# Inputs of a macaron block normalised and turned one sequence at a time, with attention's last store waited for in the block behind it

**Trace summary.** The page is one execution under the profiler, slowest core; times in us unless marked ns, Lnnn a source line. Parts: engine busy times, 40 slices in busy tenths (PEclk is TensorE's granted clock), DMA queues, the critical chain, the costliest instruction groups (busy, mean ns, idle before and its releaser), DMA issues. The chain is left out here.

```text
span 3606.7 us, 73830 instructions
## 1 busy us (share of the span) xinstructions
PE 3437.2 (95%) x20391; PEld 1477.3 (41%) x20391; DVE 3121.7 (87%) x5376; ACT 2571.2 (71%) x5307; POOL 708.9 (20%) x1200
## 2 busy tenths in 40 slices
PE   6999999999999994999999997899999999999997
PEld 3333333333333332555555554333333333333332
DVE  5898989999989886788888887899898999999986
ACT  3777777777777773666666665577777777777774
POOL 1010110111101001544545443011111111110111
PEclk7899999999999997999999999799999999999998
DMA  5333343333433332222212122433333433334332
GB/s 118 67 73 74 70 76 70 76 75 71 76 70 75 71 76 82 51 48 49 49 48 50 48 50 53 71 76 74 72 72 73 75 74 74 72 72 75 71 73 56
DMA packets 209105, 247.47 MB, mean 69 GB/s; under 512 B 33610, under 2 KB 116062, under 8 KB 208990
## 3 DMA queue, kind: packets, MB, share of 16 engines
q1 hardware_dynamic: 208990, 246.07, 34.1%
HBM read 49.98 MB, written 8.27 MB: 16 GB/s over the span
## 5 line engine op out<-in xcount | busy, mean ns | idle before, releaser
L740 DVE TENSOR_REDUCE ffn_neg_max<-ffn_score 128x2 f32<-128x1024 f32 x1536 | 1834.2, 1210 | 181.3 <-PE ffn_score L555 165.3
L655 ACT ACTIVATE ffn_probs<-ffn_shifted 128x512 f32<-128x512 f32 x3072 | 1666.0, 597 | 439.4 <-PE ffn_shifted L571 433.8
L555 PE MATMUL ffn_score<-ffn_keys,ffn_queries 48*128 48x512 f32 x3072 | 1216.0, 466 | 9.2 <-DVE ffn_neg_max L740 7.5
L571 PE MATMUL ffn_shifted<-ffn_queries,ffn_keys 50*128 50x512 f32 x3072 | 1209.3, 464 | 7.7 <-DMA ffn_queries<-ffn_neg_rows 6.1
L555 PEld LDWEIGHTS ffn_score<-ffn_keys,ffn_queries 48*128 48x128 f32 x3072 | 506.6, 188 | 1006.7 <-issue 752.0
L585 PE MATMUL ffn_mix<-ffn_probs,ffn_values 128*32 128x512 f32 x6144 | 826.1, 610 | 0.0
L571 PEld LDWEIGHTS ffn_shifted<-ffn_queries,ffn_keys 50*128 50x128 f32 x3072 | 500.1, 187 | 117.9 <-ACT ffn_probs L655 106.8
L889 POOL TENSOR_TENSOR ffn_neg_parts<-ffn_neg_max,ffn_zero 128x8 fp32r<-128x8 f32 x384 | 76.8, 200 | 2281.2 <-DVE ffn_neg_max L740 2281.2
L776 DVE STREAM_TRANSPOSE ffn_neg_rows<-ffn_neg_parts 32x32 f32<-32x32 f32 x1536 | 304.7, 198 | 19.8 <-POOL ffn_neg_parts L891 1.2
L1563 DVE TENSOR_REDUCE a_neg_max<-a_score 128x2 f32<-128x256 f32 (+3 forms) x256 | 202.9, 817 | 95.3 <-PE a_score L1318 95.3
L1474 ACT ACTIVATE a_probs<-a_score,a_neg_max 128x128 f32<-128x128 f32 (+3 forms) x512 | 265.6, 538 | 22.9 <-DVE a_neg_max L1563 21.8
(11 more groups left out here) (140 smaller groups left out, 3527.8 us busy)
## 6 DMA issues: line engine op xcount, KB each, us to landing
ffn_queries<-ffn_q_parts SPq DMA_DIRECT2D x576, 128.0 KB, 3.8
ffn_keys<-ffn_k_parts SPq DMA_DIRECT2D x576, 128.0 KB, 3.8
a_q_swap<-a_q_raw SPq DMA_DIRECT2D x256, 64.0 KB, 2.0
a_k_swap<-a_k_raw SPq DMA_DIRECT2D x256, 64.0 KB, 2.0
ffn_w_qk<-folded_weights SPq DMA_DIRECT2D x96, 129.0 KB, 2.1
ffn_w_node<-folded_weights SPq DMA_DIRECT2D x96, 128.5 KB, 3.3
ffn_w_v<-folded_weights SPq DMA_DIRECT2D x96, 64.0 KB, 3.3
ffn_queries<-ffn_neg_rows SPq DMA_DIRECT2D x384, 8.0 KB
```

The source lines that it names most:

```text
L555: mm = pe.matmul(score_bank[i], q[rows, j % 4, i * P:(i + 1) * P].bitcast(F32R), k[rows, j % 4, :].bitcast(F32R), start=True, stop=True)
L571: pe.matmul(shifted_bank[i % 2][:, :], k[rows, h % 4, i * P:(i + 1) * P].bitcast(F32R), q[rows, h % 4, :].bitcast(F32R), start=True, stop= ...
L655: act.activation(probs[g][:, h % 4, i, :], shifted_bank[i % 2][:, :], ACT.Exp).then_inc(exp_done, 1)
L740: dve.tensor_reduce(neg_max[u % 2][:, col:col + 2], score_pair[p][:, :].rearrange("p (c k) -> p c k", c=2), AX.X, ALU.max, negate=True).th ...
```

**Timings so far.**

- median of 3 timed runs: 3598.98 us (3593.33 to 3604.62)
- profiled execution, its own time: 3608.47 us
- its span in the trace: 3606.7 us
- mean granted TensorE clock: 0.967
- TensorE matmul busy: 3437.2 us (95%)
- VectorE busy: 3121.7 us (87%)
- ScalarE busy: 2571.2 us (71%)
- GpSimd busy: 708.9 us (20%)
- maxima (L740), 1536 of them: 1834.2 us, 1210 ns each

**Task.**

```python
def layernorm(x):                                # eps 1e-5
    return (x - mean(x)) / sqrt(var(x) + eps)

def ffn(inputs):                                 # [8, 512, 128]; six cells, each an 8-head attention, head size 16
    nodes = {-1: inputs}; lind = 0
    for c in range(6):
        nsrc = min(c + 1, 5); snode = c - nsrc
        eq, ek, ev = lind + nsrc - 1, lind, lind + nsrc // 2
        q = ew[c, 0] * (nodes[c - 1] @ We[eq] + be[eq])
        k = ew[c, 1] * (nodes[snode] @ We[ek] + be[ek])
        v = ew[c, 2] * (nodes[snode + nsrc // 2] @ We[ev] + be[ev])
        nodes[c] = act_w[c] * mha(q, k, v, Wq[c], Wk[c], Wv[c], Wo[c]) + q
        lind += nsrc
    return layernorm_1e6(nodes[5]) * ln_g + ln_b

x = x + 0.5 * ffn(layernorm(x))                  # first macaron half, weights We, Wq, ...
x = x + attention(layernorm(x))                  # 16 causal heads of size 64, rotary embedding
x = x + 0.5 * ffn(layernorm(x))                  # second macaron half, same weights
```

**Patch.** A macaron half normalises and turns the first group stream by stream: only stream 0 before the first body, streams 1 to 3 inside the bodies t = -2 and t = -1 (`first_turns`). The first two key products are written to the bank of the mixing, which nothing uses yet. The second group is measured in body t = -1 and behind it, and normalised and turned inside the body of step 0 (`second_turns`), again through the mixing's bank; the halving of gain and offset also moves there. Attention waits at its end for all stores but the last; the next macaron half waits for that one ahead of its loads of sequences 4 to 7.

```diff
@@ -299,7 +299,7 @@
...
-def ffn(nc, name, sems, x_in, x_out, ln_g, ln_b, folded, first_group, groups, raw_weights=None):
+def ffn(nc, name, sems, x_in, x_out, ln_g, ln_b, folded, first_group, groups, raw_weights=None, last_stored=None):
@@ -474,6 +474,18 @@
...
+        first_turns = {(-2, JOB_TURN_0): 1, (-1, 0): 2, (-1, JOB_TURN_0): 3}
+        second_turns = {(0, 2 + s): STREAMS + s for s in range(STREAMS)}
+        def first_keys(t):
+            return t is not None and t < 0
+        def k_bank(t):
+            return mix_bank if first_keys(t) else work_bank
@@ -529,15 +541,23 @@
...
                 if j == JOB_K and runs(t, 2):
-                    claim_work()
-                    pe.matmul(work_bank[:, :], w_qk[step.par][:, 0:P], nodes[:, after.node(k_slot), :],
+                    if first_keys(t):
+                        wait(pe, k_hi, after, ta, 1, 0)
+                        wait(pe, k_left, after, ta, 1, 0)
+                        pe.wait_ge(in_ready, half_norm(t + 2))
+                    else:
+                        claim_work()
+                    pe.matmul(k_bank(t)[:, :], w_qk[step.par][:, 0:P], nodes[:, after.node(k_slot), :],
                               start=True, stop=True).then_inc(k_product, 1)
-                    to_work((k_hi, after, ta, 1, 1), (k_left, after, ta, 1, 1))
+                    if not first_keys(t):
+                        to_work((k_hi, after, ta, 1, 1), (k_left, after, ta, 1, 1))
                 if j == JOB_Q and runs(t, 2):
...
                         pe.wait_ge(in_placed, passes * STREAMS + (between + 2 - STEPS) + 1)
+                    if t is not None and t + 2 < STREAMS:
+                        pe.wait_ge(in_ready, half_norm(t + 2))
                     wait(pe, node_ready, after, ta, 1, 1 - STREAMS)
@@ -577,6 +597,8 @@
...
                 g, c = divmod(n, 4)
+                if t == 1 and n == 0:
+                    pe.wait_ge(in_ready, half_norm(2 * STREAMS - 1))
                 if c == 0:
@@ -592,6 +614,8 @@
...
                 for j in range(8):
+                    if (t, j) in first_turns:
+                        turn_in(first_turns[t, j], score_bank[first_turns[t, j]])
                     for i in range(CH):
@@ -602,6 +626,14 @@
...
                     mix(step, t, j)
+                    if (t, j) in second_turns:
+                        n = second_turns[t, j]
+                        if n == STREAMS:
+                            pe.wait_ge(k_hi, passes * 2 * STEPS + 2)
+                            pe.wait_ge(k_left, passes * 2 * STEPS + 2)
+                        else:
+                            pe.wait_ge(in_ready, half_norm(n - 1))
+                        turn_in(n, mix_bank)
                     if t == STEPS and j == 3:
@@ -617,27 +649,22 @@
...
-            def inputs(group):
-                for s in range(STREAMS):
-                    pe.wait_ge(in_normed, half_norm(group * STREAMS + s))
-                    src = second_tokens[s] if group else tokens[s][:, :, :]
-                    for c in range(CH):
-                        mm = pe.transpose(score_bank[s][:, c * P:(c + 1) * P], src[:, c, :], ident[:, :])
-                    mm.then_inc(in_turned, 1)
-            def second_inputs():
+            def turn_in(n, turned):
+                pe.wait_ge(in_normed, half_norm(n))
+                src = tokens[n][:, :, :] if n < STREAMS else second_tokens[n - STREAMS]
+                for c in range(CH):
+                    mm = pe.transpose(turned[:, c * P:(c + 1) * P], src[:, c, :], ident[:, :])
+                mm.then_inc(in_turned, 1)
+            def first_scores():
                 pe.wait_ge(in_ready, half_norm(STREAMS - 1))
-                inputs(1)
-                pe.wait_ge(in_ready, half_norm(2 * STREAMS - 1))
                 pe.wait_ge(ones_ready, 6)
...
                 fold.tensor(pe)
-            inputs(0)
-            pe.wait_ge(in_ready, half_norm(STREAMS - 1))
+            turn_in(0, score_bank[0])
             to_work()
-            steps(pe, body, second_inputs)
+            steps(pe, body, first_scores)
             pe.wait_ge(node_ready, (last_group + 1) * STEPS)
@@ -689,43 +716,49 @@
...
                             wait(act, qk_placed[half][step.par], after, ta, QK_DMAS, 0, Step.half_count)
-                        act.activation(parts[step.par][:, 0, :], work_bank[:, :], ACT.Identity,
-                                       bias=w_qk[step.par][:, col:col + 1]).then_inc(hi, 1)
+                        act.activation(parts[step.par][:, 0, :], (k_bank(t) if jj == JOB_K else work_bank)[:, :],
+                                       ACT.Identity, bias=w_qk[step.par][:, col:col + 1]).then_inc(hi, 1)
             def body(step, t, between=None):
-                if t == -1:
-                    spreads(STREAMS, 0)
                 for j in range(8):
+                    if (t, j) in first_turns:
+                        take_in(first_turns[t, j], score_bank[first_turns[t, j]])
                     mixed_out(step, t, j)
...
                             work(step, t, j)
+                    if (t, j) in second_turns:
+                        take_in(second_turns[t, j], mix_bank)
                     if t == STEPS and j == JOB_NODE_CTX:
-                        spreads(2 * STREAMS, 1)
+                        spreads(range(2 * STREAMS, 3 * STREAMS), 1)
...
-            def spreads(first, eps_col):
-                for n in range(first, first + STREAMS):
+            def spreads(rows, eps_col):
+                for n in rows:
                     act.wait_ge(moments_done, norm(n))
...
-            def inputs(group):
-                for s in range(STREAMS):
-                    act.wait_ge(in_turned, half_norm(group * STREAMS + s))
-                    dst = nodes[:, s * SLOTS, :] if group == 0 else tokens[s][:, :, :].rearrange("p c n -> p (c n)")
-                    act.activation(dst, score_bank[s], ACT.Copy).then_inc(in_ready, 1)
+            def take_in(n, turned):
+                act.wait_ge(in_turned, half_norm(n))
+                dst = nodes[:, n * SLOTS, :] if n < STREAMS \
+                    else tokens[n - STREAMS][:, :, :].rearrange("p c n -> p (c n)")
+                act.activation(dst, turned[:, :], ACT.Copy).then_inc(in_ready, 1)
             act.wait_ge(consts_ready, 2)
-            spreads(0, 0)
             if fold is not None:
+                spreads(range(STREAMS), 0)
                 fold.scalar(act)
-            inputs(0)
-            steps(act, body, lambda: inputs(1))
-            spreads(3 * STREAMS, 1)
+                take_in(0, score_bank[0])
+            else:
+                spreads((0, 1), 0)
+                take_in(0, score_bank[0])
+                spreads((2, 3), 0)
+            steps(act, body, lambda: spreads(range(STREAMS, 2 * STREAMS), 0))
+            spreads(range(3 * STREAMS, 4 * STREAMS), 1)
@@ -760,7 +793,8 @@
...
                         wait(dve, hi, after, ta, 1, 1)
-                        dve.scalar_tensor_tensor(out=parts[step.par][:, 1, :], in0=work_bank[:, :],
+                        dve.scalar_tensor_tensor(out=parts[step.par][:, 1, :],
+                                                 in0=(k_bank(t) if jj == JOB_K else work_bank)[:, :],
                                                  scalar=w_qk[step.par][:, col:col + 1],
@@ -778,8 +812,10 @@
...
-            second_at = {(-2, JOB_Q): lambda: input_moments(1, (0, 1)), (-2, JOB_K): lambda: input_moments(1, (2, 3)),
-                         (-1, JOB_Q): lambda: normed(1, (0, 1)), (-1, JOB_K): lambda: normed(1, (2,))}
+            second_at = {(-2, JOB_K): lambda: normed(0, (3,)), (-1, JOB_Q): lambda: input_moments(1, (0,)),
+                         (-1, JOB_K): lambda: input_moments(1, (1,)), (0, 1): lambda: normed(1, (0,)),
+                         (0, 2): lambda: normed(1, (1,)), (0, 3): lambda: normed(1, (2,)),
+                         (0, 4): lambda: normed(1, (3,)), (0, 5): lambda: halves()}
@@ -860,18 +896,19 @@
...
-            def second_inputs():
-                normed(1, (3,))
+            def halves():
                 dve.wait_ge(const_loaded, 32)
...
-            input_moments(0, range(STREAMS))
-            normed(0, range(STREAMS))
+            input_moments(0, (0, 1))
+            normed(0, (0, 1))
+            input_moments(0, (2, 3))
+            normed(0, (2,))
             if fold is not None:
                 fold.vector(dve)
-            steps(dve, body, second_inputs)
+            steps(dve, body, lambda: input_moments(1, (2, 3)))
             out_moments(1)
@@ -916,6 +953,8 @@
...
                             pool.wait_ge(in_placed, passes * STREAMS + (between + 1 - STEPS) + 1)
+                        if ta is not None and ta < STREAMS:
+                            pool.wait_ge(in_ready, half_norm(ta))
                         pool.tensor_tensor(out=v_source[after.par][:, :], in0=nodes[:, after.node(v_slot), :],
@@ -934,7 +973,6 @@
...
```

(14 more changed lines are left out.)

**Outcome.** New time over old: 1.0019, so close to no change.

The change made the kernel slower by 0.19%: 3606.57 us median (3596.66 to 3616.16, 20 executions) against 3598.61 us median (3592.17 to 3614.86, 20 executions), ratio 1.0019 with a 95% interval of 1.0010 to 1.0028.

A forecast was written before the change was run, and what follows sets the result against it. Only the openings and the handover were to change, with TensorE full in the steps behind. First half 1.5 us lost, second half 8.5 us won, 7 us in all, plus 2 us by the clock: 3590 us, range 3576 to 3604.

The forecast's parts named there:

- the openings: Both macaron halves' openings and the handover out of attention: first half 1.5 us lost, second half 8.5 us won, 7 us in all.
- denser work: First steps, TensorE at half and full clock: denser work may raise the clock sooner, worth perhaps 2 us.
- The handover: Attention's last store to the second half's first load: only loads of sequences 4 to 7 still wait, 2.0 us off.
- The first half's query product stays: First half's opening: the query product at 47.34 us waits for folded weights, not inputs, so it does not move.
- its first maximum comes 3 us sooner: First half's opening: the first maximum, at 65.42 us before, comes perhaps 3 us sooner.
- The second half's first maximum comes 11 us sooner: Second half's opening: first query product some 6 us sooner, four normalisations leave, products close up; first maximum about 11 us sooner.
- The work moved into step 0 costs 4.5 us in each half: Step 0, each half: four normalisations and halving of gain and offset enter between maxima, TensorE takes 16 transposes; 4.5 us charged.
- The strongest way to the other side: Both halves: normalisations between maxima leave TensorE gaps, holding the low clock some 25 us longer; about 12 us each, 3615 us.

**Why the prediction was wrong.**

The kernel was forecast to take 3590 us, 9 us faster; it took 3606.57 us at the median, 0.19% slower (1.0010 to 1.0028). The time lies outside the range of 3576 to 3604 us. Two terms failed: the openings were to win 7 us and won nothing, and denser work was to win 2 us by the clock, where the clock lost 5 to 6 us.

**The main cause of the measured loss** is the second group's part of the change in the first macaron half: sequences 4 to 7 are measured later, and normalised and turned inside step 0 instead of ahead of it. This part alone made the kernel slower by 10.6 us (1.0029, interval 1.0013 to 1.0045). The first group's part alone showed no change (1.0004, 0.9987 to 1.0021), nor did the new inputs in the second half alone (1.0000, 0.9987 to 1.0013), nor the moved store wait alone (0.9995, 0.9983 to 1.0007). Most of the loss comes as time at TensorE's half clock: that is twice (1 - mean granted clock) times the span, called low-clock time here, 233 us in the changed kernel over 20 executions and 215 us in the kernel before over 81 others. Over all kernels the span follows this time at 0.333 us for each us, so 18 us more of it go with 6.0 us, of a mean difference of 7 us to these 81 and of 6.4 us to the 20 timed beside it. A like effect came without any of the change: 4.3 us of idle VectorE work between the maxima of the old step 0 made the kernel 8.8 us slower (1.0022), with 20 us more low-clock time, and a quarter more of it, in one piece ahead of the first maximum, 6.9 us (1.0021), with 15 us more.

**The handover, 2.0 us off: right.** The first load follows the issue of the last store by 0.87 us instead of 2.75 us, and by 0.87 us also where the store wait alone was moved.

**The first half's query product stays, and its first maximum comes 3 us sooner: right.** The product starts at 47.31 us instead of 47.34 us, still behind the folded weights, and the first maximum comes at 61.24 instead of 65.42 us.

**The second half's first maximum comes 11 us sooner: mis-sized.** Counted from the first load it was 6.8 us sooner (26.6 instead of 33.4 us). The first query product came 2.3 us sooner by that count, not 6 us; it waited 2.34 us for its weights from memory. Behind it, TensorE stood idle for 5.12 us until the keys had been placed by DMA:

```profile
2254.83 1.19 PE L575 MATMUL ffn_score<-ffn_keys,ffn_queries 48*128 48x512 f32 x2 [5.12 <-DMA ffn_keys<-ffn_k_parts]
```

**The work moved into step 0 costs 4.5 us in each half: mis-sized.** The end of a step is taken here at the remainder of the keys, which VectorE makes once in every step, in its last part. From the first maximum to this mark step 0 grew by 6.3 us in the first half, from 25.5 to 31.8 us, and in the second from 24.1 to 31.8 us; the 24.1 us are of an execution that had TensorE's full clock at the start of that step, and four traces of the old inputs without it have 25.3 to 25.8 us. That VectorE is the limit in the first part of the step was right: after the change it works without a wait from 64.39 to 81.6 us, and the four normalisations take 5.0 us of that, each from its reciprocal to the next maxima. What the prediction put at nothing is the 16 transposes on TensorE, four sets of 1.1 us. The first two sets follow waits of 1.15 and 0.96 us for VectorE's maxima and so take little; the last two (79.61 and 84.96 us) fall where TensorE waits for nothing. Of the 6.3 us, 5.6 us lie ahead of the remainder of the queries (at 83.29 us before, 84.71 us after) and 0.6 us between it and that of the keys, where only the last set of transposes lies. Idle VectorE work of 4.3 us at the same places grew the step by 1.6 us against the profile before, and by 3.0 us against a trace of the old inputs with the same clock in 65 to 70 us. How the rest divides between transposes and normalisations no run shows; the transposes were not tried alone.

**The sum.** In the two profiles the end of step 0 came 2.1 us later in the first half, where 1.5 us were forecast to be lost, and 1.0 us sooner in the second (59.2 instead of 60.2 us behind the issue of attention's last store), where 8.5 us were forecast to be won. So about 1 us was lost where 7 us won were forecast, an error of about 8 us, nearly all of it in the second half: its early start was taken some 4 us too large, and its price about 3 us too small. Single traces carry this to some 3 us only. With the old inputs and the full wait for the stores the mark of the second half stands at 60.1 to 63.4 us behind the last store in six traces, that of the first half at 88.6 to 91.0 us in three; with the new inputs they stand at 60.1 to 60.2 us in two (59.2 us in the one with the moved store wait) and at 92.5 to 93.0 us in three. Against the means of the old, the changed kernel's marks come about 3 us later and 2.5 us sooner, again nothing won.

**The clock, 2 us won by denser work: wrong in sign.** This was the second error, about as large. The strongest way to the other side named a low clock that lasts longer, and with it most of what was measured, but gave it 12 us in each half, where a loss is shown only with the first half changed, some 6 us for the whole change. It put this down to gaps that normalisations between the maxima leave on TensorE; idle work ahead of all maxima cost nearly the same, so such gaps are not shown to be the reason. In single executions the full clock comes either 6 to 8 us behind the key remainder of step 0 in the first half (seven of ten traces), or 22 to 29 us behind it. With the late rise the next step, from key remainder to key remainder, takes 33.1 to 36.0 us, with the early one 27.9 to 28.8 us. Both rises were seen with the old and with the new inputs, so the change does not fix one of them; it shifts how much half-clock time the mean execution has. Of 81 executions of the kernel before, 32 had less than 205 us of low-clock time; of the changed kernel's 20 none, with the second group's part alone none of 12, with the idle work inside step 0 none of 12, but with the new inputs in both halves and the full wait for the stores 3 of 12.

**The pair of profiles misled.** The kernel before was profiled in an execution with 238 us of low-clock time, the changed one with 209 us, one of the two lowest of its 20. At 0.333 us for each us this makes 10 us of the difference of the spans, 12 us in favour of the change.

**What stays open.** No run shows why a step 0 that ends some 2 to 6 us later brings 15 to 27 us more half-clock time; the step's own delay at half clock is part of these. It need not be the late rise: the trace of the second group's part alone rose early, and what it lacked was a spell at full clock between 40 and 100 us, where the nine others had one or two of 3 to 7 us. The second half's opening has both rises as well, the late one, 32 us behind the key remainder, in two of seven traces with the old inputs there and in none of three with the new; that is too few to tell a difference. The new inputs in both halves without the store change showed only 3.6 us more low-clock time, where 12.3 us were found with them in the first half alone; with 12 executions each, whose low-clock times scatter by 15 to 18 us, both differences are uncertain by about 10 us, so that is no contradiction, but the size of the effect is uncertain by several us. About 1 to 2 us of the loss stands beside the clock.

In the profile before, TensorE was busy 5.00 of 5.00 us in every window from 80 to 120 us and stayed at 0.50 until 120 us, so a full engine was not enough for the rise in that execution. The Trainium skill, "TensorE: Matmul & The Clock Gate", section "What's actually happening", says that the throttled state is the default and that activity releases it. The trace agrees on the two levels (0.50 and 1.00); the windows just named show activity without that release. The same section notes that the point of the rise varies between runs of one kernel; the runs agree, with 96 us and 120 us for the same first half.

**What to carry to other kernels.**

Work moved into a step is paid on whichever engine has no wait left there. Price each piece at the place where it lands: here the normalisations counted in full, as VectorE had no wait left, and the transposes, at the half clock that held there, where TensorE no longer waited for VectorE. Where differences of a few tenths of a per cent count, compare the mean granted clock over many executions before reading a gain or a loss off two traces, and read each trace only for distances between marks that recur in every step, over stretches at the same granted clock: the same instructions had the end of step 0 at 88.6 and at 91.0 us. Take each part of such a change by itself: the first group's part and the store showed no loss here, and the loss came with one part in one place.

**What the runs showed of the hardware.**

TensorE ran 40 us without a gap in its records at half clock before it rose (80 to 120 us, busy 5.00 of 5.00 us, granted clock 0.50), and in another execution of the same first half only some 16 us (rise at 96 us). A late rise lengthened the step behind it by 4 to 8 us, and in the second half by 9 us (37.4 us instead of 27.9 to 28.8 us). The clock also fell back: in the profile before it rose at 62 us and fell at 65.5 us, though TensorE was busy 3.70 of 5.00 us in the window from 60 us and 4.54 of 5.00 us in the next.

Between executions of one and the same kernel the low-clock time ran from 187 to 268 us over 81 executions, and nearly all of their spread goes with it: the span's scatter about the line of 0.333 us for each us is 1.5 to 2 us, where the times themselves range over 16 to 26 us.
